# Attention over 32 tiles: parts stored as eight copies, sums moved back for two tiles at once, GpSimd's product with the factors placed later in the round

### Which function is being tuned?

```python
def reference(x, ctx_2048, g_xattn, g_ffn, ...):
    # x and ctx_2048: (64, 64, 256)
    def _L0_xattn_ref(q, k, v, gamma):          # 8 heads of 8 channels; the 256 columns are the positions
        scale = 1.0 / jnp.sqrt(jnp.asarray(dq, dtype=q.dtype))
        qk = jnp.einsum('bhdq,bhdl->bhql', qh, kh) * scale
        sm = jax.nn.softmax(qk, axis=-1)
        ret = jnp.einsum('bhql,bhdl->bhdq', sm, vh)
        return gamma * ret.reshape(B, Dv, Lq)
    ...
    x = x + jnp.tanh(g_xattn[0]) * _L0_xattn_ref(_layernorm(x, axis=-1), ctx_2048, ctx_2048, L0_xattn_gamma)
    x = x + jnp.tanh(g_ffn[0]) * _L0_ffn_ref(_layernorm(x, axis=-1), ...)
    x = x + jnp.tanh(g_xattn[1]) * _L1_xattn_ref(_layernorm(x, axis=-1), ctx_2048, ...)
    x = x + jnp.tanh(g_ffn[1]) * _L1_ffn_ref(_layernorm(x, axis=-1), ...)
    return x
```

### What does the change do?

The scratch of the parts now has eight planes for a tile instead of two times six. The parts are held in the order query high, middle, low, context low, middle, high; one transfer stores all six in planes 1 to 6, and a second stores the two high parts again in planes 0 and 7: two transfers of 384 KB and 128 KB in place of five. `pack` gets the same contents as before by four transfers of half the size instead of two. The sums, denominators, factors and values now move for two tiles at once, in even rounds, with rows twice as long. VectorE inverts the denominators of a pair in odd rounds, in the round after the one in which SyncE issues their transfer. GpSimd multiplies the sums with the factors and adds them at the end of odd rounds, one round after SyncE issues the factors' transfer, and after the round's `rate` instead of ahead of it.

```diff
@@ -251,9 +251,9 @@
 
         pack = carve(SLOTS * 2 * HEADS * D).rearrange("p (s k h l) -> p s k h l", s=SLOTS, k=2, h=HEADS)
         vT = carve(2 * 2 * 1024).bitcast(F32).rearrange("p (u a b h c) -> p u a b h c", u=2, a=2, b=2, h=HEADS)
-        num = carve(2 * 2 * D).bitcast(F32).rearrange("p (u l) -> p u l", u=2)
-        factor = carve(2 * 2 * D).bitcast(F32).rearrange("p (u l) -> p u l", u=2)
-        v_in = carve(2 * D).bitcast(F32)
+        num = carve(2 * 2 * D).bitcast(F32)
+        factor = carve(2 * 2 * D).bitcast(F32)
+        v_in = carve(2 * 2 * D).bitcast(F32).rearrange("p (u c) -> p u c", u=2)
         probs = sb("probs", [P, PROBS, 2, D])
         parts = sb("parts", [P, 2, 6, D], BF16)
         z = sb("z", [P, D])
@@ -265,9 +265,9 @@
         neg_max = sb("neg_max", [P, 2, 2, HEADS, 2])
         neg_parts = sb("neg_parts", [P, 2, 2, 2 * HEADS], BF16)
         neg_rows = sb("neg_rows", [64, 2, P], BF16)
-        pv_sb = sb("pv_sb", [P, 2, 2, D])
-        den = sb("den", [P, 2, 32])
-        inverse = sb("inverse", [P, 2, 32])
+        pv_sb = sb("pv_sb", [P, 2, 2, 2, D])
+        den = sb("den", [P, 2, 64])
+        inverse = sb("inverse", [P, 2, 64])
 
         s1 = psum("s1", [P, 4, 512])
...
             def store_parts(T):
                 u = T % 2
                 sp.wait_ge(sem("parts"), 2 * T + 2)
                 if T >= 2:
-                    sp.wait_ge(sem(f"pack_in{(T - 2) % SLOTS}"), 32 * ((T - 2) // SLOTS + 1))
+                    sp.wait_ge(sem(f"pack_in{(T - 2) % SLOTS}"), 64 * ((T - 2) // SLOTS + 1))
                 done = sem(f"parts_out{u}")
-                for k in range(2):
-                    p0, p1 = parts[:, u, 3 * k:3 * k + 3, :], parts[:, u, 3 * k:3 * k + 2, :]
-                    if k == 0:
-                        p0, p1 = (parts[:, u, i:i + 1, :].to_broadcast([P, c, D]) for i, c in ((0, 3), (1, 2)))
-                    sp.dma_start(parts_dram[u, k, 0:3].rearrange("t r l -> r t l"), p0).then_inc(done, 16)
-                    sp.dma_start(parts_dram[u, k, 3:5].rearrange("t r l -> r t l"), p1).then_inc(done, 16)
-                sp.dma_start(parts_dram[u, :, 5].rearrange("k r l -> r k l"), parts[:, u, 2:4, :]).then_inc(done, 16)
+                sp.dma_start(parts_dram[u, 1:7].rearrange("t r l -> r t l"), parts[:, u, :, :]).then_inc(done, 16)
+                sp.dma_start(parts_dram[u, 0:8:7].rearrange("t r l -> r t l"), parts[:, u, 0:6:5, :]).then_inc(done, 16)
 
             def load_pack(T):
                 u, s = T % 2, T % SLOTS
-                sp.wait_ge(sem(f"parts_out{u}"), 80 * (T // 2 + 1))
+                sp.wait_ge(sem(f"parts_out{u}"), 32 * (T // 2 + 1))
                 at_least(sp, sem("s2_head"), PER_TILE * (T - SLOTS + 1))
                 if T < SLOTS:
                     sp.wait_ge(sem("pack_ones"), T + 1)
+                terms = parts_dram[u].rearrange("t (d b r) l -> b t d (r l)", d=DH, b=2)
                 for b in range(2):
-                    src = parts_dram[u].rearrange("k t (d b r) l -> b (t d) k (r l)", d=DH, b=2)[b]
-                    sp.dma_start(pack[64 * b:64 * b + 48, s, :, :, :].rearrange("p k h l -> p k (h l)"), src
-                                 ).then_inc(sem(f"pack_in{s}"), 16)
+                    for at, first, apart in ((0, 1, 3), (24, 0, 5)):
+                        src = bass.AP(terms.tensor, terms[b, first].offset,
+                                      [[P * D, 3], [2 * HEADS * D, DH], [apart * P * D, 2], [1, HEADS * D]])
+                        sp.dma_start(pack[64 * b + at:64 * b + at + 24, s, :, :, :].rearrange("p k h l -> p k (h l)"), src
+                                     ).then_inc(sem(f"pack_in{s}"), 16)
 
...
-            def store_pv(T):
-                u = T % 2
-                sp.wait_ge(sem("pv_sb"), 2 * T + 2)
-                if T >= 2:
-                    sp.wait_ge(sem(f"num_in{u}"), 16 * (T // 2))
+            def store_pv(j):
+                u = j % 2
+                sp.wait_ge(sem("pv_sb"), 4 * j + 4)
+                if j >= 2:
+                    sp.wait_ge(sem("num_in"), 16 * (j - 1))
                 for w in range(2):
-                    sp.dma_start(pv_dram[u, :, w], pv_sb[:, u, w, :]).then_inc(sem(f"pv_out{u}"), 16)
-                at_least(sp, sem("inverse"), T - 1)
-                sp.dma_start(den[:, u, :], bass.AP(pv_sb, (8 * 4 + 2 * u) * D, [[16 * 4 * D, 8], [D, 2], [1, D]])
+                    sp.dma_start(pv_dram[u, :, w], pv_sb[:, u, w, :, :].rearrange("p t l -> p (t l)")
+                                 ).then_inc(sem(f"pv_out{u}"), 16)
+                at_least(sp, sem("inverse"), j - 1)
+                sp.dma_start(den[:, u, :], bass.AP(pv_sb, (8 * 8 + 4 * u) * D, [[16 * 8 * D, 8], [1, 4 * D]])
                              ).then_inc(sem(f"den_in{u}"), 16)
 
-            def store_inverse(T):
-                u = T % 2
-                sp.wait_ge(sem("gained"), T + 1)
-                if T >= 2:
-                    sp.wait_ge(sem(f"factor_in{u}"), 16 * (T // 2))
-                sp.dma_start(inverse_dram[u].rearrange("(p c) -> p c", c=32), inverse[:, u, :]
+            def store_inverse(j):
+                u = j % 2
+                sp.wait_ge(sem("gained"), j + 1)
+                if j >= 2:
+                    sp.wait_ge(sem("factor_in"), 16 * (j - 1))
+                sp.dma_start(inverse_dram[u].rearrange("(p c) -> p c", c=64), inverse[:, u, :]
                              ).then_inc(sem(f"inverse_out{u}"), 16)
 
-            def load_ratio(T):
-                u = T % 2
-                sp.wait_ge(sem(f"pv_out{u}"), 32 * (T // 2 + 1))
-                at_least(sp, sem("x_done"), T - 1)
-                sp.dma_start(num[:, u, :], t["num_dram"][u]).then_inc(sem(f"num_in{u}"), 16)
-                sp.wait_ge(sem(f"inverse_out{u}"), 16 * (T // 2 + 1))
-                src = inverse_dram[u].rearrange("(r l) -> r l", l=D).unsqueeze(0).to_broadcast([DH, 2 * HEADS, D])
-                sp.dma_start(factor[:, u, :], src).then_inc(sem(f"factor_in{u}"), 16)
+            def load_ratio(j):
+                u = j % 2
+                sp.wait_ge(sem(f"pv_out{u}"), 32 * (j // 2 + 1))
+                at_least(sp, sem("x_done"), j)
+                sp.dma_start(num, t["num_dram"][u]).then_inc(sem("num_in"), 16)
+                sp.wait_ge(sem(f"inverse_out{u}"), 16 * (j // 2 + 1))
+                src = inverse_dram[u].rearrange("(r l) -> r l", l=2 * D).unsqueeze(0).to_broadcast([DH, 2 * HEADS, 2 * D])
+                sp.dma_start(factor, src).then_inc(sem("factor_in"), 16)
 
...
@@ -387,25 +386,26 @@
                              (t["g"][:, 4:5], t["gamma0_dram"]), (t["g"][:, 5:6], t["decay_dram"])):
                 sp.dma_start(dst, src).then_inc(sem("gains_in"), 16)
             load_rows(2)
-            for m in range(-5, TILES + 2):
+            for m in range(-5, TILES + 3):
+                j = m // 2
                 if 0 <= m + 1 < TILES:
                     load_maxima(m + 1)
-                if 0 <= m - 2:
-                    store_inverse(m - 2)
+                if m % 2 == 0 and 0 <= j - 2:
+                    store_inverse(j - 2)
                 if 0 <= m + 4 < TILES:
                     load_pack(m + 4)
-                if 0 <= m - 2:
-                    load_ratio(m - 2)
+                if m % 2 == 0 and 0 <= j - 2:
+                    load_ratio(j - 2)
                 if m == -3:
                     for u in range(2):
                         sp.dma_start(vT[:, u, :, :, :, :].rearrange("p a b h c -> p (a b h c)"), t["blank_dram"]
                                      ).then_inc(sem("vT_in"), 16)
-                if 0 <= m - 1 < TILES:
-                    store_pv(m - 1)
+                if m % 2 == 0 and 0 <= j - 1 < TILES // 2:
+                    store_pv(j - 1)
                 if 0 <= m + 5 < TILES:
                     store_parts(m + 5)
-                if 0 <= m + 2 < TILES:
-                    load_values(m + 2)
+                if m % 2 == 0 and 0 <= j + 1 < TILES // 2:
+                    load_values(j + 1)
                 if 4 <= m + 9 < TILES and (m + 9) % 2 == 0:
                     load_rows((m + 9) // 2 + 1)
 
...
             def split(T, k, src):
                 u, done, order = T % 2, sem("split"), 2 * T + 1 - k
-                hi, mid, lo = (parts[:, u, 3 * k + i, :] for i in range(3))
+                hi, mid, lo = (parts[:, u, 5 - i if k else i, :] for i in range(3))
                 nc.gpsimd.tensor_copy(hi, src).then_inc(done, 1)
...
-            def add(T):
-                u = T % 2
-                pool.wait_ge(sem(f"num_in{u}"), 16 * (T // 2 + 1))
-                pool.wait_ge(sem(f"factor_in{u}"), 16 * (T // 2 + 1))
-                nc.gpsimd.tensor_tensor(num[:, u, :], num[:, u, :], factor[:, u, :], ALU.mult).then_inc(sem("ratio"), 1)
-                pool.wait_ge(sem("ratio"), T + 1)
-                nc.gpsimd.tensor_tensor(x[:, T, :], x[:, T, :], num[:, u, :], ALU.add).then_inc(sem("x_done"), 1)
```

(92 more changed lines are left out.)

### What did one profiled run look like?

How to read it: one execution, slowest core, us unless ns; L and a number is a source line. 1 busy time by engine, 2 the same in 40 slices (tenths; PEclk the granted TensorE clock), 3 DMA queues, 4 the chain that set the end, 5 groups by cost and what they waited for, 6 DMA issues and landing times.

```text
span 1468.9 us, 24645 instructions
## 1 busy us (share of the span) xinstructions
PE 1225.1 (83%) x8932; PEld 585.1 (40%) x8932; DVE 974.6 (66%) x1802; ACT 740.5 (50%) x1262; POOL 651.0 (44%) x934
## 2 busy tenths in 40 slices
PE   2786778888893541998998998998998998999988
PEld 0232223322231321445445445545444544545435
DVE  6886767878852755477478487478477578558334
ACT  1585767878786051652562552563563563553221
POOL 6455555666523032264264264264264264254141
PEclk9998889999997755999999999999999999999999
DMA  7888988888733000000000000000000000000000
GB/s 190 212 218 225 225 222 206 214 206 202 189 86 121 15 15 0 1 15 1 15 15 1 15 15 1 16 15 1 15 16 0 15 16 1 15 15 1 15 0 15
DMA packets 106682, 102.15 MB, mean 70 GB/s; under 512 B 18369, under 2 KB 93634, under 8 KB 106306
## 3 DMA queue, kind: packets, MB, share of 16 engines
q1 hardware_dynamic: 105266, 94.02, 25.4%
q10 hardware_dynamic: 1296, 6.55, 1.5%
HBM read 60.70 MB, written 38.80 MB: 68 GB/s over the span
## 4 chain that ended last, share of the span: by engine, by line
issue 26%; POOL 23%; PE 8%; DVE 3%; ACT 1%; POOLq 0%; DVEq 0%
PE X L1325 6%; POOL weighted L863 6%; POOL mixed L869 5%; POOL weighted L858 5%; POOL hq L887 2%; POOL x L915 2%; POOL sm L847 1%; PE Y L1458 1%; DVE x L1208 1%; ACT d L998 1%; DVE st L1063 1%; DVE d L1202 1%; POOL sm L842 1%; PE Y L1450 1%; POOL sm L844 0%
## 5 line engine op out<-in xcount | busy, mean ns | idle before, releaser
L597 DVE TENSOR_REDUCE neg_max<-s 128x4 f32<-128x1024 f32 x256 | 297.8, 1209 | 23.8 <-PE s L634 23.0
L546 ACT ACTIVATE probs<-s 128x512 f32<-128x512 f32 x512 | 277.2, 604 | 53.6 <-PE s L629 49.5
L1325 PE MATMUL X<-a_masked,area 128*128 128x512 bf16 x1344 | 303.8, 379 | 0.0
L629 PE MATMUL s<-area 50*128 50x256 bf16 x1024 | 184.2, 287 | 72.4 <-DVE neg_max L597 57.5
L634 PE MATMUL s<-area 48*128 48x256 bf16 x1024 | 183.9, 299 | 35.5 <-DMA area<-parts_scratch 25.2
L1325 PEld LDWEIGHTS X<-a_masked,area 128*128 128x128 bf16 x1344 | 130.3, 98 | 152.0 <-DVE gated L1074 1.5
L1325 PE MATMUL X<-xT_hi,area 128*128 128x512 bf16 x576 | 173.4, 383 | 18.4 <-DVE gated L1074 18.4
L858 POOL TENSOR_TENSOR weighted<-gated,rw_rows 128x512 f32<-128x512 f32 x56 | 70.9, 1266 | 258.7 <-issue 150.7
L937 ACT ACTIVATE sil<-X 128x512 f32<-128x512 f32 x112 | 66.8, 596 | 226.8 <-PE X L1325 226.8
L658 PE MATMUL pv<-probs,area 128*32 128x256 f32 x2048 | 172.6, 411 | 0.3 <-ACT probs L546 0.3
L1074 DVE TENSOR_TENSOR gated<-sil,X 128x512 f32<-128x512 f32 x112 | 76.9, 687 | 134.6 <-ACT sil L937 133.5
(11 more groups left out here) (190 smaller groups left out, 2109.6 us busy)
## 6 DMA issues: line engine op xcount, KB each, us to landing
area<-parts_scratch SPq DMA_DIRECT2D x64, 384.0 KB, 6.0
parts_scratch<-parts SPq DMA_DIRECT2D x64, 192.0 KB, 4.4
parts_scratch<-parts SPq DMA_DIRECT2D x96, 128.0 KB, 4.5
pv_scratch<-pv_sb SPq DMA_DIRECT2D x64, 128.0 KB
area<-in_values_dram SPq DMA_DIRECT2D x32, 128.0 KB, 4.0
area<-pv_scratch SPq DMA_DIRECT2D x32, 128.0 KB
area<-inverse_scratch SPq DMA_DIRECT2D x32, 128.0 KB
h<-summaries SPq DMA_DIRECT2D x32, 128.0 KB
```

Source lines behind the costliest of these rows:

```text
L546: nc.scalar.activation(probs[:, i % PROBS, :, :].rearrange("p a q -> p (a q)"), s2[:, place_of_head[i] % 3, :], ACT.Exp, scale=SCALE).then ...
L597: nc.vector.tensor_reduce(neg_max[:, T % 2, :, h, :], s1[:, 2 * (n % 2):2 * (n % 2) + 2, :].rearrange("p b (m l) -> p b m l", m=2), AX.X, ...
L629: last = nc.tensor.matmul(s2[:, r % 3, k * D:(k + 1) * D], second[rows2, 1, k * P:(k + 1) * P], second[rows2, 0, :], start=True, stop=True)
L1325: last = mm(out, lhs[a], rhs[b], start=start and i == k == 0, stop=stop and 3 * i + k == n - 1, skip_group_check=True)
```

### How fast was the old version?

| What | Before |
|---|---|
| median of 3 runs | 1474.16 us (1466.49 to 1479.13) |
| the profiled execution | 1470.7 us, span 1468.9 us |
| busy over the whole span | PE 83%, DVE 66%, ACT 50%, POOL 44% |
| DMA, first 480 us | 193 GB/s, 100587 packets, 92.41 MB |

### Did it help?

Change in run time: -1.7%.

| | before | after |
|---|---|---|
| median of 4 runs | 1474.77 us (1466.49 to 1479.13) | 1446.69 us (1439.37 to 1449.36) |
| ratio | 1 | 0.9829, 95% interval 0.9802 to 0.9857 |
| span of the profiled execution | 1468.9 us | 1444.0 us |

What follows compares the result with a forecast made beforehand. VectorE sets the pace; the three coupled engines would hold each other up at around 11.7 us a round instead of 13.3. About 1.6 us x 31 rounds, 50 us, less some 4 us of tail, saves 46 us: 1428 us, range 1400 to 1460.

Steps and rivals of the forecast that it cites:

- VectorE's wait for the denominators: In the attention, the reciprocal's wait for the denominators' transfer, 2.5 us a round, would all but vanish: 80 us at most.
- that chain: GpSimd's wait for the factors, 93.5 us, and behind it ScalarE's 39.6 us for the rate, would go the same way.
- the less full queues: Stores of the parts fall from 768 to 512 KB a tile and paired rows lengthen, so queues should run less full.
- 1.6 us a round: Saving kept in each attention round, around 11.7 us instead of 13.3; over 31 rounds 50 us.
- The 13.3 us a round: Round length before the change, from 84 maxima, eight to a round, between 150 and 290 us: 10.5 rounds.
- The direction: The kernel gets faster: chance 0.85 for faster by over 1%, 0.10 for within 1%, 0.05 for slower by over 1%.
- The longer tail: The last two tiles come back together, so the tail grows by a few us, some 4 us in the sum.
- The way to the other side: Even rounds' bundle delays the pack; TensorE waits about 6 us every second round: 1490 us; slower by over 1%: chance 0.05.

### Why the time fell, and why by less than forecast

**The main cause is the lighter work of the DMA queue.** Storing the parts as eight copies alone, 512 KB in two transfers instead of 768 KB in five (with four half-size loads of the pack for two), took the kernel from 1471.0 to 1457.5 us. Everything else of the change without it reached only 1464.8. In the changed kernel, storing 256 KB a tile once more, by one more transfer and with all orders kept, took back three quarters of the gain: 1463.0 us, a ratio of 0.9956 instead of 0.9829. The weight load's wait for the pack then grew from 18.5 to 28.2 us (100 to 400 us). Three more stores of only 8 KB took back half of the gain (1457.3 us, 0.9915), so an issue added to SyncE's queue has a price beside the bytes. How much the change itself gained by fewer issues is not shown: for the parts it has only one less a tile (five stores and two loads became two and four). The pairing takes off three and a half more, but is in the kernel that reached only 1464.8.

**The step that failed: that VectorE's wait for the denominators was the price, 2.5 us a round and up to 80 us.** With the reciprocal and what follows it moved one round on, and nothing else, this wait was gone from the trace, and the time fell by 3.7 us only (1467.4 against 1471.0). A second wait had run beside it. In the long round at 115 us before the change, VectorE waited 6.35 us for the denominators, while GpSimd waited 7.09 us for the factors ahead of computing the next rate (what ScalarE normalizes the next rows with) and ScalarE 5.49 us for that rate ahead of the next exponential. What the first wait was worth shows in the undisturbed rounds, 0.65 to 0.9 us each and not 2.5. Once it was gone, TensorE stood for the second: its matmuls' waits for ScalarE's exponential rose from 1.0 to 39.3 us (100 to 400 us), up to 7.2 us at once. The forecast counted that chain as something that goes along, not as a second limit, and named the less full queues without a term in its sum. With both waits gone and the old parts, TensorE waited for the parts on their way back and for the maxima. All these were transfers landing late, at a DMA share of 0.84 to 0.87; which engine shows the wait depends on the order of the queue.

**The size: 1.6 us a round was read from a disturbed mean.** The 13.3 us a round came from a stretch that mixes rounds of about 11.85 us with rounds of 14 to 18, in which TensorE had stood and its clock was down to 0.50. The undisturbed round fell to 11.14 us, 0.7 us less; over 14 us were eight rounds before and five after. ScalarE's last copy of the maxima came at 409.8 us instead of 435.2, 25.4 us earlier for all 32 rounds, where 50 had been forecast. The traces, one of each kernel, tell the two parts of the change apart: the reciprocal moved alone made the undisturbed round short (mostly 10.93 to 11.2 us) but left seven rounds over 14 us, up to 19.7; the eight copies alone left it mostly at 11.4 to 11.9 us, with five rounds over 14 us. Only both together have short rounds and few over 14 us.

**What held.** The direction and the range of 1400 to 1460 us held: 1446.7 us, ratio 0.9829. The range held in part by luck: everything but the eight copies gave 1464.8 us, outside it, and the queue's lighter load, which the sum left out, made up for a wait that was priced too high. The waits of VectorE, GpSimd and ScalarE named did vanish (56.0 to 0.8, 93.5 to none, 39.6 to 1.2 us from 100 to 400 us). The longer tail was sized well: from the start of the last maximum to the next stage's first VectorE instruction 44.3 us instead of 39.8, with 4 forecast. The way to the other side, a pack delayed by the pairs' bundle of transfers, did appear, with waits of up to 4.0 us, but did not undo the gain. Putting the parts ahead of that bundle gave 1442.8 us, with 9.5 us of the reciprocal's wait back, so the order alone does not free the rest.

**What stays open.** The two halves alone gave 1.05 and 0.27%, both together 1.71%; the intervals (0.9845 to 0.9944 for the first) are too wide to say that they help each other. Whether bytes or the number of packets make the load was not separated: from before to after, 106682 packets fell to 73783 and 102.15 MB to 93.73. The runs lean to the bytes: at 102 MB in both, the kernel with the reciprocal moved alone (106682 packets) and the one with everything but the eight copies (91192) took 1467.4 and 1464.8 us, while the eight copies alone, with 89274 packets but 93.76 MB, took 1457.5; their orders differ too, so this is not shown. Of the 24.9 us between the two profiled spans, 4.0 lie behind the attention, 3.4 of them in one VectorE instruction that took 3.63 us in the one trace and 0.22 in the other; the cause is open.

### What carries over to other kernels?

When several engines wait for transfers of one queue, here with the DMA engines busy for 0.87 of the time, the longest wait in the profile need not be the price: deferring one consumer let the next late transfer show, and taking work off the queue helped all of them. Before counting a wait as a gain, look for a second one that runs beside it and ends at the same engine. Read the round from its undisturbed case and its long cases apart, not from a mean.

### What did the hardware show?

A stand of TensorE cost more than its length: after the 5.50 us stand before, and after the 7.20 us stand with the reciprocal moved, the granted clock of the next microseconds was 0.50, and the round took 18.0 and 19.7 us, 6.2 and 8.8 us more than the undisturbed rounds of 11.85 and 10.93. A store's issue on SyncE can itself stretch; two of the same transfer of 128 KB in the changed kernel (start, us, what):

```profile
134.84 4.07 SPq L331 DMA_DIRECT2D parts_scratch<-parts  x1
...
148.37 0.54 SPq L331 DMA_DIRECT2D parts_scratch<-parts  x1
```

It took 4.07 us behind the pairs' bundle and 0.54 us in the round after; SyncE issues nothing else in that time. So it goes in all rounds from 100 to 380 us: 2.63 to 7.33 us behind the bundle, 0.54 to 1.87 in the rounds between. What holds the issue was not tested.
